# A windowed-attention and feed-forward block on eight cores: one of four normalised tiles on ScalarE, the fp8 cast on GpSimd

**Profile.** One profiled execution on the slowest core, in us unless ns is written; L12 is line 12 of the kernel. 1 busy time (PEld: TensorE's weight loads), 2 busy tenths in 40 slices (PEclk: granted clock), 3 DMA queues, 4 the chain that ended last, 5 costly groups with the idle time before them and its releaser, 6 DMA issues. The chain is left out here.

```text
span 1088.2 us, 34753 instructions; the slowest of 8 cores (1062.6 to 1088.2 us)
## 1 busy us (share of the span) xinstructions
PE 833.8 (77%) x13965; PEld 643.0 (59%) x13965; DVE 752.8 (69%) x2481; ACT 604.6 (56%) x1223; POOL 494.4 (45%) x451
## 2 busy tenths in 40 slices
PE   0775888888776588888877578888877667898875
PEld 0654766666555476666655466666655456666653
DVE  0282278999982157999986157899998014469997
ACT  0184057878652037878754037978754102678874
POOL 4151035666661025666664025566665100356675
PEclk9998789999976779999988789999985678879997
DMA  9535511112124711112113811112122460001111
GB/s 285 159 95 88 114 53 46 55 51 68 46 66 78 121 50 45 53 46 67 52 60 72 140 57 46 53 46 68 53 64 76 72 114 16 17 17 46 45 46 58
DMA packets 39011, 76.33 MB, mean 70 GB/s; under 512 B 6784, under 2 KB 35656, under 8 KB 36288
## 3 DMA queue, kind: packets, MB, share of 16 engines
q1 hardware_dynamic: 35649, 54.67, 19.1%
q10 hardware_dynamic: 3200, 19.40, 7.7%
HBM read 41.55 MB, written 12.58 MB: 50 GB/s over the span
## 5 line engine op out<-in xcount | busy, mean ns | idle before, releaser
L611 ACT ACTIVATE kept<-ps 64x256 f32<-64x256 f32 (+3 forms) x384 | 187.8, 489 | 244.4 <-issue 131.0
L611 ACT ACTIVATE area<-ps 128x384 f32<-128x384 f32 (+4 forms) x449 | 222.4, 551 | 169.0 <-PE ps L601 69.0
L950 POOL TENSOR_TENSOR small<-small,power 128x4 f32<-128x4 f32 (+3 forms) x109 | 142.2, 1305 | 104.5 <-DVE small L768 102.2
L853 DVE COPY v_own<-ps 128x476 f32<-128x476 f32 (+2 forms) x58 | 37.9, 657 | 183.1 <-PE ps L468 183.1
L980 POOL TENSOR_TENSOR area<-area 128x768 f32<-128x768 f32 x64 | 94.2, 1473 | 135.4 <-DVE area L888 135.4
L774 DVE TENSOR_SCALAR area<-kept,meanvar,small 128x96 f32<-128x96 f32 x315 | 130.3, 468 | 0.1
L931 DVE TENSOR_SCALAR area<-area,cols 128x512 f16<-128x512 f16 x192 | 122.4, 691 | 0.2 <-ACT area L611 0.2
L371 PE MATMUL ps<-wv_s,win 97*64 97x96 f32 x1428 | 94.1, 281 | 26.0 <-ACT win L611 23.6
L468 PE MATMUL ps<-area,conv_halo 64*64 64x68 f32 (+1 forms) x1536 | 66.6, 245 | 57.7 <-DMA area<-v_own 57.7
L1001 POOL TENSOR_TENSOR area<-area 128x384 f32<-128x384 f32 x64 | 58.5, 913 | 109.9 <-DVE area L939 109.9
L881 DVE TENSOR_TENSOR area<-ps,table 128x384 f32<-128x384 f32 x144 | 66.2, 506 | 52.3 <-PE ps L438 50.0
(11 more groups left out here) (73 smaller groups left out, 1624.8 us busy)
## 6 DMA issues: line engine op xcount, KB each, us to landing
kept<-in_xr SPq DMA_DIRECT2D x93, 192.0 KB, 2.4
area<-in_xw SPq DMA_DIRECT2D x64, 192.0 KB, 2.4
out<-area SPq DMA_DIRECT2D x64, 192.0 KB, 1.9
area<-v_own SPq DMA_DIRECT2D x48, 151.9 KB
area<-v_own ACTq DMA_DIRECT2D x48, 151.9 KB
conv_own<-in_own ACTq DMA_DIRECT2D x4, 1536.0 KB, 16.8
conv_halo<-in_halo ACTq DMA_DIRECT2D x4, 768.0 KB, 29.1
area<-v_own SPq DMA_DIRECT2D x64, 38.0 KB
```

The lines of the kernel that those rows point to most:

```text
L611: return nc.scalar.activation(o, i, ACT.Copy, scale=scale)
L950: gp.tensor_tensor(small[:, k, 2, lo:hi], small[:, k, 1, lo:hi], power[:, lo:hi], ALU.pow).then_inc(s_rl, 1)
```

**Old kernel.**

| what | value |
|---|---|
| time, median of 3 | 1086.23 us |
| the profiled execution | 1090.0 us |
| its span, slowest core (core 4) | 1088.2 us |
| spans of the eight cores | 1062.6 to 1088.2 us |
| granted TensorE clock, mean of a core | 0.886 to 0.904 |
| busy: PE | 833.8 us (77%) |
| busy: DVE | 752.8 us (69%) |
| busy: ACT | 604.6 us (56%) |
| busy: POOL | 494.4 us (45%) |
| fp8 cast (L936), DVE | 65.5 us in 64, 1024 ns each |
| normalisation (L774), DVE, in setup and steps | 130.0 us in 314, 468 ns each |
| bias and ReLU (L931), DVE | 122.4 us in 192, mean 0.69 us |

**Reference program.**

```python
def q_mul(x): ...                      # round to fp8 e5m2
def q_acc(x): ...                      # round to fp16
def _qlinear(x, W, b):
    y = q_acc(einsum('bsk,nk->bsn', q_mul(x), q_mul(W)))
    return q_acc(y + q_mul(b))
def _L0_conv_ref(x, ...):              # V, QK = 1x1 convolutions of x
    out = window_attention(roll(Q, K, V)) with bias table and shift mask
    conv = depthwise_5x5(reflect_pad(V))
    return conv1x1(conv + out, Wp, bp)
x = x + _L0_conv_ref(_ln_c(x), ...)    # _ln_c: (v - m) / sqrt(s + 1e-6) over channels
t = to_tokens(x)                       # (B, 256*256, 96)
h = relu(_qlinear(_ln_t(t), W1, b1))   # 96 -> 384
t = t + _qlinear(h, W2, b2)            # 384 -> 96
```

**Patch.** Of a unit with four tiles, VectorE normalises three in the step loop, and ScalarE the fourth, as `rstd * x + (-mean * rstd)`, with the bias product made by VectorE; a new count (`s_xna`) tells TensorE, VectorE and the loads that ScalarE's tile is done. Units with fewer tiles stay on VectorE. The cast of y16 to z8 moves from VectorE, after the ReLU, to GpSimd, between the fp8 product for h8 and the output's sum.

```diff
+        def whole(u, wrap):
+            return unit_of(u, wrap)[2] == UNIT
+        def whole_until(u, wrap):
+            return sum(whole(k, wrap) for k in range(u + 1))
...
 (SyncE)
                     if n >= 2 and in_range(n + XIN_RING - 2, nxt):
+                        sp.wait_ge(s_xna, whole_until(n - 2, nxt))
                         load_x(band + 1, n + XIN_RING - 2, True)
...
 (TensorE)
                         pe.wait_ge(s_xn, n - 1)
+                        pe.wait_ge(s_xna, whole_until(n - 2, nxt))
...
 (ScalarE, after the copies to v_s)
+                    if in_range(n - 1, nxt) and whole(n - 1, nxt):
+                        u = n - 1
+                        act.wait_ge(s_nm, whole_until(u, nxt))
+                        if u >= XN_RING:
+                            act.wait_ge(s_back, u + 1 - XN_RING)
+                        nc.scalar.activation(xn[u % XN_RING][:, 3, :], xin[u % XIN_RING][:, 3, :], ACT.Identity,
+                                             bias=small[:, u % 3, 0, 7:8], scale=small[:, u % 3, 2, 7:8]).then_inc(s_xna, 1)
...
 (VectorE)
                             dve.wait_ge(s_xn, n - 2)
+                            dve.wait_ge(s_xna, whole_until(n - 3, nxt))
...
                         dve.wait_ge(s_rl, measured(u, nxt))
+                        if whole(u, nxt):
+                            v.scalar_tensor_tensor(small[:, u % 3, 0, 7:8], meanvar[:, u % 3, 7:8, 0], -1.0,
+                                                   small[:, u % 3, 2, 7:8], ALU.mult, ALU.mult).then_inc(s_nm, 1)
...
-                        for t in range(unit_of(u, nxt)[2]):
+                        for t in range(3 if whole(u, nxt) else unit_of(u, nxt)[2]):
                             last = normalise(u, t)
...
                         last.then_inc(s_z16, 1)
-                        dve.wait_ge(s_z16, c3 + 1)
-                        if c3 >= 2:
-                            dve.wait_ge(s_f2, c3 - 1)
-                        v.tensor_copy(z8[c3 % 2], y, saturate=False).then_inc(s_z8, 1)
...
 (GpSimd, after the product that makes h8)
+                    if c3 is not None:
+                        pool.wait_ge(s_z16, c3 + 1)
+                        if c3 >= 2:
+                            pool.wait_ge(s_f2, c3 - 1)
+                        gp.tensor_copy(z8[c3 % 2], y16[c3 % 2], saturate=False).then_inc(s_z8, 1)
                     if c4 is not None:
                         pool.wait_ge(s_o16b, c4 + 1)
                         gp.tensor_tensor(t_ring[c4 % T_RING], t_ring[c4 % T_RING], o16, ALU.add).then_inc(s_ob, 1)
```

More of the change, by code:

```diff
@@ L975, in body @@
                     back = n - 1 if 1 <= n <= UN else None
-                    c1, c4 = chunks(n)[1], chunks(n)[4]
+                    _, c1, _, c3, c4 = chunks(n)
                     if n < UN:
```

**Outcome.** Faster: a run takes 4.4% less time than it did.

The changed kernel took 1039.98 us (median), against 1085.76 us for the kernel before in the same runs: a ratio of 0.9561 (95% interval 0.9522 to 0.9599). One of the changed kernel's four runs took 1065.91 us, with granted clocks of 0.821 to 0.867 on the cores of one die; it counts in the median and not in the ratio. The profiled execution took 1040.57 us, with a span of 1038.7 us on its slowest core (core 0); the cores' spans ran from 1012.9 to 1038.7 us, their mean granted clocks from 0.895 to 0.918.

What follows compares the result with a forecast made beforehand. The prediction took VectorE to set the pace where the change acts. 48 casts at 0.9 us and 16 at 0.6 us make 53 us, with some 5 us given back: likeliest 1038 us, between 1012 and 1078 us.

Steps and rivals of the forecast that it cites:

- VectorE sets the pace of a full step: In a full attention step, casts start 10.40 us apart and VectorE's operations stand back to back between them.
- The cast is worth 0.9 us a step: On VectorE in a full step, the 0.96 us cast counts in full; 0.9 us a step was taken for the change.
- The tile hardly counts, since VectorE would only wait earlier behind the same GpSimd work: On VectorE, dropping the fourth normalisation (0.47 us) hardly counts: its operations queue earlier behind the same GpSimd work.
- GpSimd needs 1.5 us for the cast and has the room in full steps: Before GpSimd's subtraction, idle 1.01 us: a 1.5 us cast makes it slip a little, but the next operation waits anyway.
- ScalarE has room for the tile, and VectorE's new bias product is small: Per unit, ScalarE has room for 0.45 us, and the bias product adds 0.13 us on VectorE.
- The sum: 48 casts at 0.9 us and 16 at 0.6 us, 53 us, less 5 us for TensorE: Over all bands, the casts' gain of 53 us, less some 5 us given back, leads to 1038 us.
- the 5 us given back for TensorE's own chain and a slower clock: TensorE's scores, exp and turning take near 9.3 us a step and its clock may fall: some 5 us lost.
- The way to the other side: a cast of 2.9 us makes 1105 us: GpSimd closes the cycle: full steps grow 0.15 us, last band's 0.75 us, about 1105 us; slower by over 0.3%: chance 0.12.

**Why the prediction was right in its time, and where its steps missed.**

The change made the kernel 4.4% faster (ratio 0.9561), and the prediction of 1038 us stood beside 1040 us measured. The main cause is the fp8 cast leaving VectorE. With the cast alone on GpSimd the kernel took 1042.25 us (0.956 of the kernel before, 1090.71 us in those runs); with the tile alone on ScalarE it took 1081.03 us (0.9909). That the two times are so close is luck in part: three terms of the sum missed and offset each other.

In what follows a full step is one of the nine of a band from its 7th to its 16th subtraction of the maxima, and the tail runs from the 16th subtraction to the band's last output sum.

**VectorE sets the pace of a full step.** Right for the part of the step in which the cast stood; through the rest GpSimd does. VectorE's operations stood back to back in a step of 10.41 us; with the cast moved the step is 9.45 us, and with the tile moved too 9.35 us. But back to back is not free of waiting. In a step of the kernel after, VectorE works from the end of its bias and ReLU to its statistics (4.35 us); then GpSimd, which had waited for these, works without a gap through the powers, an addition, a subtraction and the fp8 product for h8 (4.51 us), and VectorE's next bias and ReLU end 0.41 us behind that product. With 0.07 us between the two stretches this is the whole step of 9.34 us. In 25 or 26 of the 27 full steps of the first three bands, in each kernel here, bias and ReLU end 0.40 to 0.42 us after that product, with three normalisations or four, and with the cast on either engine. The cast stood behind this point, where VectorE leads, so it counted in full. GpSimd's cast does not close the step, since cutting it to a third left 9.35 us.

**The cast is worth 0.9 us a step.** Nearly: 0.96 us. Its issue slot was 0.87 us. It also had to wait for the end of the ReLU that it reads: from the ReLU's start to the next operation was 2.14 us with the cast following, and 2.04 us with the output's bias, which needs nothing of it.

**The tile hardly counts, since VectorE would only wait earlier behind the same GpSimd work.** Right in the size: 0.10 us a step on top of the cast, 0.08 us alone, where one normalisation costs 0.47 us on average. The lines bear out the reason. Before, four normalisations took 1.91 us and ended 0.08 us after GpSimd's addition to the attention output:

```profile
718.77 1.91 DVE L774 TENSOR_SCALAR area<-kept,meanvar,small 128x96 f32<-128x96 f32 x4
...
719.34 1.26 POOL L987 TENSOR_TENSOR area<-area,v_own 128x384 f32<-128x384 f32 x1
```

In a full step of the kernel after, three took 1.73 us and ended 0.07 us after that addition. They took 0.80 us in a tail, where GpSimd ran only the powers:

```profile
781.30 2.01 POOL L967 TENSOR_TENSOR small<-small,power 128x8 f32<-128x8 f32 x1
...
781.67 0.80 DVE L791 TENSOR_SCALAR area<-kept,meanvar,small 128x96 f32<-128x96 f32 x3
```

No run took GpSimd's operations away from beside them, so the waiting itself is read from such lines and not isolated. The Trainium skill, "SBUF — State Buffer", section "Who interferes with whom", says that VectorE's fast modes of copies and scalar operations and GpSimd's instructions exclude each other from a shared pair of ports for a whole instruction. The trace agrees beside the addition (1.73 us) and not beside the powers (0.80 us), which did not hold the normalisations up.

**GpSimd needs 1.5 us for the cast and has the room in full steps.** Right: 1.51 us. The subtraction of the maxima slipped as forecast: in a full step the maxima were ready 2.2 us after the ReLU, where 2.5 us was forecast, and the output's sum ended 2.5 us after it, where 2.6 us was forecast. The slip cost nothing, because the powers after it wait for VectorE's statistics (0.53 us left). The Trainium skill, "GPSIMD Engine Reference", section 4.1, puts operations with one input near the line rate and those with two inputs at about half; the trace agrees, with 1,536 elements cast in 1.51 us and 768 subtracted in 1.47 us.

**ScalarE has room for the tile, and VectorE's new bias product is small.** Right: the tile took 0.47 us on ScalarE, where 0.45 us was forecast, and no engine waited for it. The product took 0.23 us on average, where 0.13 us was forecast.

**The sum: 48 casts at 0.9 us and 16 at 0.6 us, 53 us, less 5 us for TensorE.** This is the step that missed, in three terms that offset each other. First, every cast was priced as one of a full step. Six of a band's sixteen casts fall in the tail: there 19.8 us were forecast (18 at 0.9 us, 6 at 0.6 us) and 10.9 us measured (11.7 us on the mean of the eight cores), and none of it in the last band (31.59 us before, 31.62 us after). There GpSimd's cast sits in the last chunks' chain: cut to a third it made that tail 28.45 us, done twice 40.7 us. Why the longer cast, 1.51 us instead of 0.96 us, did not lengthen that tail is not shown. Second, the full steps gave more: 34.3 us where 27 at 0.9 us and 9 at 0.6 us make 29.7 us, with 1.03 us in the first three bands and 0.72 us in the last. Third, the 5 us given back for TensorE's own chain and a slower clock did not come. The windows of a stretch of full steps and of the last convolution, before (core 4) and after (core 0), give us, the busy times of PE, PEld, DVE, ACT and POOL, then the granted clock, the share of DMA and GB/s:

```profile
708.00:788.00 80.00, 68.53 (x1230) 51.70 (x1228) 78.73 (x239) 63.05 (x127) 52.92 (x47) 1.00 0.17 54
837.00:918.00 81.00, 55.54 (x953) 46.84 (x951) 25.61 (x72) 8.88 (x18) 6.53 (x11) 0.73 0.41 74
```

```profile
698.00:762.00 64.00, 61.16 (x1104) 46.89 (x1105) 62.96 (x215) 61.06 (x124) 56.25 (x48) 1.00 0.21 67
805.00:879.00 74.00, 52.99 (x950) 44.54 (x948) 24.69 (x72) 10.53 (x22) 6.97 (x11) 0.77 0.43 80
```

The clock is full (1.00, that is 2.4 GHz) in the steps before and after, though TensorE's busy share there rose from 86% to 96%, and no lower in the convolution. The stretches outside the steps kept their sum (343.9 and 344.1 us; 333.5 and 333.4 us on the mean of the eight cores).

**The way to the other side: a cast of 2.9 us makes 1105 us.** Casting twice, 2.98 us, took 1100.78 us, 1.0% above the kernel before. The time was near, its parts were not: full steps were 10.32 us, not 0.15 us above the 10.41 us of before, and the last band's 9.05 us, 0.1 us above and not 0.75 us. The loss lay in the last band's tail (40.7 us against 31.6 us) and in the stretches outside the steps (349.6 us against 343.9 us; 339.5 us against 333.5 us on the mean of the eight cores), for which no run shows a cause.

Open: how near TensorE, busy for 96% of a full step, and ScalarE, busy for 95%, are to closing the step next, since no run shortened the loop of VectorE and GpSimd further; and the part of the tile's 0.9% that full steps do not explain.

**What to carry to other kernels.**

A list without gaps can still contain waiting: look for operations that always end just after another engine's. Of two operations moved off the same gapless list here, the cast, which stood where its own engine led, was worth 0.96 us a step, its issue slot plus the wait on its operand; the normalisation, which stood where GpSimd led, was worth 0.1 us. The engine that takes an operation must stay within its own wait in that step: here 1.5 us fitted beside a wait of 1.0 us because the operation behind it waited 0.5 us for something else, and 3.0 us did not. Price a move by stage and not by count: the change gave 1.0 us in full steps of the first three bands, 0.7 us in the last band's and nothing in its tail. An operation whose mean time is well above its undisturbed time (0.47 us against 0.27 us for a normalisation here) is a poor thing to count as gain, because the waiting passes to the next one.

**What was not expected of the hardware.**

In this kernel VectorE's small additions with two SBUF operands stretch beside GpSimd too, and not only its normalisations and ReLU. The output's bias, 0.35 us undisturbed, took 1.02 us when it started 0.03 us after a GpSimd product, in a tail of the kernel after:

```profile
784.02 0.83 POOL L1014 TENSOR_TENSOR kept<-area,small 128x384 fp8e5<-128x384 f32 x1
```

```profile
784.05 1.02 DVE L956 TENSOR_TENSOR area<-area,b_s 128x384 f16<-128x384 f16 x1 [0.79 <-ACT area L621]
```

Its mean rose from 401 to 483 ns with the change. The row maximum over 768 elements kept 953 ns in both kernels, although the cast ran beside it in full steps. And GpSimd's cast to fp8 took 0.67 us for 512 elements and 1.51 us for 1,536, 0.82 ns for each element more; its fp32 copies took 0.40 us for 256 and 0.72 us for 640, 0.83 ns for each element more.
